# State scan of a sequence model: dt*u*B kept in PSUM, one channel chunk at a time

## The edit

The unit becomes the outer structure: four groups (half of the tokens, chunk of the channels), and in each the 16 states one after the other. B is spread into `Pbu` (two buffers in PSUM); VectorE multiplies it in place by `dtu`, and the scan reads the product from there. B and C are spread again for each group. `Pcb` and `Py` are single; `bu` in SBUF is gone. The product with silu(z) moves from VectorE to GpSimd for three groups of four. The loops have four states ahead of the repeated part instead of two.

```diff
-                dA, bu, hst, hc = twice("dA"), twice("bu"), twice("hst"), twice("hc")
-                cs = [sb(f"cs{p}", [128, NH], f32, on) for p in range(2)]
+                dA, hst, hc, cs = twice("dA"), twice("hst"), twice("hc"), twice("cs")
                 ym = u
-                Pbb, Pcb = ps("Pbb", [128, NH], f32, on), ps("Pcb", [128, NH], f32, on)
-                Py = [ps(f"Py{c}", [128, NH], f32, on) for c in range(CH)]
+                Pbu = [ps(f"Pbu{p}", [128, NH], f32, on) for p in range(2)]
+                Pcb, Py = ps("Pcb", [128, NH], f32, on), ps("Py", [128, NH], f32, on)
...
+                    def unit(g):
+                        def one(n, at, parity, place):
+                            if g == 0 and place == 0:
+                                spread(Pbu[0], 0, 0, 0, s_b)
+                                spread(Pcb, 1, 0, 0, s_c)
+                                spread(Pbu[1], 0, 1, 0, s_b)
+                            elif place != NS - 1:
+                                pe.wait_ge(s_h, at)
+                                spread(Pbu[1 - parity], 0, n + 1, g // CH, s_b)
...
+                            if place != NS - 1:
+                                pe.wait_ge(s_ccopy, at + 1)
+                                spread(Pcb, 1, n + 1, g // CH, s_c)
...
+                            if place == 1 and g:
+                                pe.wait_ge(s_skip, g)
+                            if place != 0:
+                                add_up(at - 1, 1 - parity, opens=place == 1)
+                            if place == NS - 1:
+                                add_up(at, parity)
+                        return one
...
                 @block.scalar
...
+                            if g or place is None or place > 1:
+                                act.wait_ge(s_h, at - 1)
+                            act.activation(dA[parity][:, :], dt[c][:, toks(h)], ACT.Exp,
                                            scale=acoef[:, bass.ds(n + c * NS, 1)]).then_inc(s_dA, 1)
+                            act.wait_ge(s_c, at + 1)
+                            if g or place is None or place > 1:
+                                act.wait_ge(s_hc, at - 1)
+                            act.activation(cs[parity][:, :], Pcb[:, :], ACT.Copy).then_inc(s_ccopy, 1)
...
                 @block.vector
...
-                            dve.tensor_tensor(bu[parity][c][:, :], dtu[c][:, toks(half[0])], Pbb[:, :], ALU.mult).then_inc(s_bu, 1)
-                        for c in range(CH):
-                            dve.wait_ge(s_dA, at * CH + c + 1)
-                            dve.wait_ge(s_bu, at * CH + c + 1)
-                            if not first:
-                                dve.wait_ge(s_hc, (at - 2) * CH + c + 1)
-                            dve.tensor_tensor_scan(hst[parity][c][:, :], dA[parity][c][:, :], bu[parity][c][:, :], 0.0,
+                            dve.tensor_tensor(Pbu[parity][:, :], dtu[c][:, toks(h)], Pbu[parity][:, :], ALU.mult).then_inc(s_bu, 1)
+                            dve.wait_ge(s_dA, at + 1)
+                            dve.wait_ge(s_bu, at + 1)
+                            if g or place is None or place > 1:
+                                dve.wait_ge(s_hc, at - 1)
+                            dve.tensor_tensor_scan(hst[parity][:, :], dA[parity][:, :], Pbu[parity][:, :], 0.0,
                                                    ALU.mult, ALU.add).then_inc(s_h, 1)
...
                 @block.gpsimd
...
+                            if g and place == 3:
+                                h, c = divmod(g - 1, CH)
+                                pool.wait_ge(s_skip, g)
+                                pool.tensor_tensor(ym[c][:, toks(h)], ym[c][:, toks(h)], zs[c][:, toks(h)],
+                                                   ALU.mult).then_inc(s_ym, 1)
+                            pool.wait_ge(s_ccopy, at + 1)
+                            pool.wait_ge(s_h, at + 1)
+                            if g or place is None or place > 1:
+                                pool.wait_ge(s_y, at - 1)
+                            pool.tensor_tensor(hc[parity][:, :], hst[parity][:, :], cs[parity][:, :], ALU.mult).then_inc(s_hc, 1)
```

More of the change, by code:

```diff
@@ L851, in mamba_scan, with units @@
             with ExitStack() as on:
-                (s_dtu, s_fresh, s_b, s_c, s_dA, s_bu, s_h, s_ccopy, s_hc, s_y, s_ym, s_ym0, s_skip, s_o, s_x) = (
-                    sem(f"v_{n}", on) for n in "dtu fresh b c dA bu h ccopy hc y ym ym0 skip o x".split())
+                (s_dtu, s_fresh, s_b, s_c, s_dA, s_bu, s_h, s_ccopy, s_hc, s_y, s_skip, s_ym, s_ymlast, s_o, s_x) = (
+                    sem(f"v_{n}", on) for n in "dtu fresh b c dA bu h ccopy hc y skip ym ymlast o x".split())
                 def twice(n):
-                    return [[sb(f"{n}{p}_{c}", [128, NH], f32, on) for c in range(CH)] for p in range(2)]
-                dA, bu, hst, hc = twice("dA"), twice("bu"), twice("hst"), twice("hc")
-                cs = [sb(f"cs{p}", [128, NH], f32, on) for p in range(2)]
+                    return [sb(f"{n}{p}", [128, NH], f32, on) for p in range(2)]
+                dA, hst, hc, cs = twice("dA"), twice("hst"), twice("hc"), twice("cs")
                 ym = u
-                Pbb, Pcb = ps("Pbb", [128, NH], f32, on), ps("Pcb", [128, NH], f32, on)
-                Py = [ps(f"Py{c}", [128, NH], f32, on) for c in range(CH)]
+                Pbu = [ps(f"Pbu{p}", [128, NH], f32, on) for p in range(2)]
+                Pcb, Py = ps("Pcb", [128, NH], f32, on), ps("Py", [128, NH], f32, on)
                 two = range(HALVES)
+                GROUPS = HALVES * CH
+                LAST = GROUPS * NS - 1
                 def toks(h):
                     return slice(h * NH, (h + 1) * NH)
[L868 to L873, removed]
+                def units(g, eng, one):
+                    for n in range(4):
+                        one(n, g * NS + n, n % 2, n)
+                    with eng.Fori(4, NS - 2, 2) as n:
                         for p in range(2):
-                            one(n + p, n + (h * NS + p), p, False, False, None)
-                    for p in range(2):
-                        one(NS - 2 + p, h * NS + NS - 2 + p, p, False, p == 1, None)
+                            one(n + p, n + (g * NS + p), p, None)
+                    for n in (NS - 2, NS - 1):
+                        one(n, g * NS + n, n % 2, n)
                 block = on.enter_context(nc.Block())
@@ L890, in add_up @@
                     def add_up(at, parity, opens=False):
-                        for c in range(CH):
[L892 to L919, removed]
-                        for k in range(0, NH, BANK):
[L921 to L925, removed]
+                        pe.wait_ge(s_hc, at + 1)
@@ new lines, in add_up @@
+                        for k in range(0, NH, BANK):
+                            last = pe.matmul(Py[:, k:k + BANK], ident[:, :], hc[parity][:, k:k + BANK], start=opens,
+                                             stop=True, skip_group_check=True)
+                        last.then_inc(s_y, 1)
+                    def unit(g):
[7 more added lines that the diff above has]
+                                spread(Pbu[1 - parity], 0, n + 1, g // CH, s_b)
+                            elif g + 1 < GROUPS:
+                                pe.wait_ge(s_h, at)
+                                spread(Pbu[1 - parity], 0, 0, (g + 1) // CH, s_b)
+                            else:
+                                pe.wait_ge(s_h, at)
+                                pe.wait_ge(s_ym, CH)
+                                output_projection(0, 0, BANK * HALVES, range(CH))
+                            if place != NS - 1:
+                                pe.wait_ge(s_ccopy, at + 1)
+                                spread(Pcb, 1, n + 1, g // CH, s_c)
+                            elif g + 1 < GROUPS:
+                                pe.wait_ge(s_ccopy, at + 1)
+                                spread(Pcb, 1, 0, (g + 1) // CH, s_c)
+                            if place == 1 and g:
[5 more added lines that the diff above has]
+                        return one
@@ L926, in output_projection @@
+                    def output_projection(h, start, stop, chunks):
+                        for k in range(start, stop, BANK):
+                            for c in chunks:
+                                last = pe.matmul(Pbu[h][:, k:k + BANK], mat("outp", c, 128), ym[c][:, h * NH + k:h * NH + k + BANK],
                                                  start=(c == 0), stop=(c == CH - 1))
+                        if CH - 1 in chunks:
                             last.then_inc(s_o, 1)
[L929 to L944, removed]
+                    for g in range(GROUPS):
+                        units(g, pe, unit(g))
+                    pe.wait_ge(s_ym, CH + 1)
+                    output_projection(1, 0, NH, (0,))
+                    for q in two:
```

(102 more changed lines are left out.)

## What the kernel has to compute

```python
def step(h, inp):
    dt_t, B_t, C_t, u_t = inp
    dA = jnp.exp(dt_t[:, :, None] * A)
    h = h * dA + (dt_t * u_t)[:, :, None] * B_t[:, None, :]
    y = jnp.einsum('bdn,bn->bd', h, C_t)
    return (h, y)
...
_, ys = jax.lax.scan(step, h0, seq)
y = jnp.transpose(ys, (1, 0, 2)) + u * D_param
y = y * jax.nn.silu(z)
return jnp.einsum('bsd,ed->bse', y, out_proj_w)
```

## The kernel as it stood

| what | before |
|---|---|
| time, median of 3 runs | 669.9 us |
| span of the profiled execution | 667.1 us |
| VectorE busy | 514.5 us (77%) |
| TensorE matmul busy | 493.0 us (74%) |
| ScalarE busy | 310.7 us (47%) |
| GpSimd busy | 280.2 us (42%) |
| scan on VectorE, 64 instructions | 206.8 us, mean 3270 ns |
| `bu` on VectorE, 64 instructions | 74.3 us, mean 1199 ns |
| `hc` on GpSimd, 64 instructions | 208.2 us, mean 3272 ns |

### Its profile

How to read it: one execution, slowest core, us unless ns; L and a number is a source line. 1 busy time by engine, 2 the same in 40 slices (tenths; PEclk the granted TensorE clock), 3 DMA queues, 4 the chain that set the end, 5 groups by cost and what they waited for, 6 DMA issues and landing times. The chain is left out here.

```text
span 667.1 us, 7136 instructions
## 1 busy us (share of the span) xinstructions
PE 493.0 (74%) x2211; PEld 235.7 (35%) x2211; DVE 514.5 (77%) x543; ACT 310.7 (47%) x381; POOL 280.2 (42%) x174
## 2 busy tenths in 40 slices
PE   4998999887266666555665555568967899999975
PEld 1584585332022222222222222223332354545531
DVE  2563564647999999999999999996577677888713
ACT  3538638865533333333323333320541455566646
POOL 1222023402677777777757777777760000000000
PEclk9998998999588888899788888888985898999988
DMA  3300000000000000000000000000054111222001
GB/s 99 123 0 2 0 1 2 0 0 0 1 0 0 0 0 0 0 0 0 0 0 0 0 0 0 0 1 0 16 134 140 48 36 46 53 53 62 13 1 63
DMA packets 12218, 14.89 MB, mean 22 GB/s; under 512 B 2481, under 2 KB 9505, under 8 KB 12066
## 3 DMA queue, kind: packets, MB, share of 16 engines
q1 hardware_dynamic: 8442, 11.64, 6.1%
q10 hardware_dynamic: 3752, 2.93, 1.5%
HBM read 9.94 MB, written 4.19 MB: 21 GB/s over the span
## 5 line engine op out<-in xcount | busy, mean ns | idle before, releaser
L1025 POOL TENSOR_TENSOR hc<-hst,cs 128x1024 f32<-128x1024 f32 x64 | 208.2, 3272 | 77.5 <-DVE hst L991 56.6
L991 DVE TENSOR_TENSOR_SCAN hst<-dA,bu 128x1024 f32<-128x1024 f32 x64 | 206.8, 3270 | 0.0
L894 PE MATMUL Py<-hc,ident 128*128 128x512 f32 x256 | 138.2, 690 | 4.5 <-POOL hc L1025 4.5
L886 PE MATMUL Pbb<-bc,sel 128*128 128x512 bf16 x64 | 23.6, 458 | 110.1 <-DVE bu L985 102.5
L1450 DVE TENSOR_REDUCE mx<-S 128x2 f32<-128x512 f32 x128 | 84.2, 685 | 25.1 <-PE S L1312 23.3
L954 ACT ACTIVATE dA<-dt,acoef 128x1024 f32<-128x1024 f32 x64 | 73.1, 1147 | 63.9 <-DVE hst L991 60.3
L1431 ACT ACTIVATE E<-S 128x1024 f32<-128x1024 f32 x64 | 65.2, 1023 | 64.5 <-PE S L1380 64.4
L894 PEld LDWEIGHTS Py<-hc,ident 128*128 128x128 f32 x256 | 58.6, 230 | 74.0 <-issue 59.9
L959 ACT ACTIVATE cs<-Pcb 128x1024 f32<-128x1024 f32 x32 | 32.7, 1023 | 108.6 <-POOL hc L1025 87.5
L985 DVE TENSOR_TENSOR bu<-dtu,Pbb 128x1024 f32<-128x1024 f32 x64 | 74.3, 1199 | 1.4 <-PE Pbb L886 1.4
L1312 PE MATMUL S<-kst,qst 67*128 67x256 bf16 x256 | 56.0, 307 | 9.0 <-DMA kst<-k_parts 7.1
(11 more groups left out here) (248 smaller groups left out, 692.6 us busy)
## 6 DMA issues: line engine op xcount, KB each, us to landing
w<-a_w SPq DMA_DIRECT2D x1, 1396.0 KB, 6.0
qst<-q_parts SPq DMA_DIRECT2D x14, 96.0 KB
kst<-k_parts SPq DMA_DIRECT2D x14, 96.0 KB
xT<-a_x SPq DMA_DIRECT2D x2, 512.0 KB, 7.6
out<-xT SPq DMA_DIRECT2D x4, 256.0 KB, 2.0
qst<-q_parts SPq DMA_DIRECT2D x14, 64.0 KB
kst<-k_parts SPq DMA_DIRECT2D x14, 64.0 KB
q_parts<-qpart SPq DMA_DIRECT2D x3, 256.0 KB, 2.3
```

The lines of the kernel that those rows point to most:

```text
L886: last = pe.matmul(out_[:, k:k + BANK], sel[:, bass.ds(n + which * NS, 1), :], bc[:, h * NH + k:h * NH + k + BANK], start=True, stop=True)
L894: last = pe.matmul(Py[c][:, k:k + BANK], ident[:, :], hc[parity][c][:, k:k + BANK], start=opens, stop=True, skip_group_check=True)
L991: dve.tensor_tensor_scan(hst[parity][c][:, :], dA[parity][c][:, :], bu[parity][c][:, :], 0.0, ALU.mult, ALU.add).then_inc(s_h, 1)
L1025: pool.tensor_tensor(hc[parity][c][:, :], hst[parity][c][:, :], cs[parity][:, :], ALU.mult).then_inc(s_hc, 1)
```

## Forecast, written ahead of the run

VectorE, never resting in the state scan, was taken as the bound: 64 units x (4.40 - 3.50) = 57.6 us off 669.9, plus 3 for TensorE's lower clock, less 3 for a shorter tail: 612 us, range 599 to 636.

## Measured

The edit saved 7.4% of the run time.

| what | before | after |
|---|---|---|
| time, median | 670.7 us (669.3 to 677.4, 4 runs) | 623.2 us (617.6 to 625.5, 4 runs) |
| span of the profiled execution | 667.1 us | 620.8 us |
| scan stage | 300.6 us | 250.6 us |
| last layer, unchanged code | 195.5 us | 199.2 us |

The ratio is 0.926, with a 95% interval of 0.919 to 0.933. The scan stage is counted from 171 us on, and ends where VectorE's first memset of the last layer starts (471.58 and 421.62 us). It lost 50.0 us, and the last layer, whose code is the same, took 3.7 us more in this execution.

A forecast was written before the change was run, and what follows sets the result against it.

The forecast's parts named there:

- The unit: State scan, VectorE: one product and one scan fall from 4.40 to 3.5 us, 57.6 us less over 64 units.
- a unit's 2.7 us on TensorE: State scan, TensorE: doubled spreads 0.87 us plus sum 1.8 us a unit at full clock, fitting beside VectorE.
- stretches at the lower clock: State scan: TensorE needs over 5 us a unit there and VectorE waits; 3 us added in all.
- the shorter tail: After the state scan's units: a shorter tail, 3 us taken off.
- The rival named: State scan: scan still excludes GpSimd or is slower from PSUM; about 4.7 us a unit, 690 us; chance of slower 0.05.

## Review

### Why the prediction was right, and 11 us too hopeful

**The cause.** The kernel is 47.5 us faster (670.7 to 623.2 us) because VectorE's scan and GpSimd's product no longer exclude each other. Before, about half of the scans took 4.44 us and the others 2.26; after, all 64 take 2.29, beside products of GpSimd that take 2.36 us every time. With the product put back into SBUF and everything else left as changed, the kernel took 689.5 us. With only half of the scans reading PSUM and the loops in their old order, it took 615.6 us. With GpSimd doing a quarter of its columns and VectorE untouched, it took 613.5 us in one execution. The new order of the loops is therefore not a source of the gain. It makes room in PSUM for the product, and it costs something itself (250.6 us in the scan stage, against 244.8 in the old order with half of the scans reading PSUM). The change also moves three products with silu(z) from VectorE to GpSimd, a term that the prediction left out. Before, two of them took VectorE 3.3 us each; with their skip terms (the part of u that is added to y) they made the stretch around them 4.6 us longer than two usual pairs. That move was not run by itself. It is not needed for the gain: the kernel of 615.6 us keeps these products on VectorE.

The Trainium skill, page "SBUF — State Buffer", section "SBUF: two separate sides", says that VectorE and GpSimd share one pair of ports as an exclusive lock, held for a whole instruction, and that a VectorE instruction with two SBUF inputs takes part in it against a GpSimd instruction that reads SBUF. The traces agree in both directions: GpSimd's product takes 4.16 to 4.18 us where a scan from SBUF is ahead of it and 2.36 us alone, and the scan takes 3.3 to 4.4 us where GpSimd is ahead and 2.26 us alone.

**The unit.** A unit is one state of one group, a product and a scan of 128x1024; a group is half of the tokens and half of the channels, with 16 units. The prediction read 4.40 us a unit before and estimated 3.5 us after, from 1.16 us for the product, 2.26 for the scan and a little for the one waiting on the other. The trace has 3.50 us outside the loops, and inside them 3.55 to 3.69 us on the mean of a group. The term was right; what it missed is 4.4 us over all units, from register work of the loop between product and scan. Before, two products and two scans alternated, and VectorE had no idle time ahead of any scan. Now the scan waits for the instruction just ahead of it, and work on registers between the two is exposed. The scan at 216.12 us, for one, started 0.19 us after its product, though its decay had been ready for 3.5 us. Written out, the loops lost these gaps and the scan stage fell from 250.6 to 246.8 us.

**TensorE.** The prediction said that a unit's 2.7 us on TensorE fits into VectorE's 3.5, and allowed 3 us for stretches at the lower clock. On average it fits, and the granted clock of the scan stage rose from 0.86 to 0.96. The step that failed is to take TensorE's work as evenly spread. At the end of each of the first three groups its in-order queue holds two sums, each of which waits for GpSimd, in front of a spread that VectorE needs. The timeline at the first joint:

```profile
228.82 1.21 DVE L982 TENSOR_TENSOR Pbu<-dtu,Pbu 128x1024 f32<-128x1024 f32 x1
...
230.12 2.29 DVE L987 TENSOR_TENSOR_SCAN hst<-dA,Pbu 128x1024 f32<-128x1024 f32 x1
231.44 1.98 PE L889 MATMUL Py<-hc,ident 128*128 128x512 f32 x4 [1.51 <-POOL hc L1021]
...
233.26 0.59 PE L882 MATMUL Pbu<-bc,sel 128*128 128x512 bf16 x2
...
233.90 1.23 DVE L982 TENSOR_TENSOR Pbu<-dtu,Pbu 128x1024 f32<-128x1024 f32 x1 [1.49 <-PE Pbu L882]
```

The buffer that the product at 233.90 needs was free from 228.91 us on, when the last scan of the group before ended. Yet the spread into it came at 233.26, behind a sum that could start only at 231.44, when GpSimd was done. VectorE stood 1.49 us. There are three such joints, 4.5 us. Behind the skip term TensorE stands once more: 2.7 us idle until VectorE has emptied `Py`, then four passes in 3.78 us instead of 1.98, at a granted clock of 0.50 from 238.7 to 242.5 us, the lower of the two levels. VectorE waits 1.21 us for it here and 0.69 us after the third joint:

```profile
237.42 1.26 DVE L967 SCALAR_TENSOR_TENSOR u<-u,cols,Py 128x1024 f32<-128x1024 f32 x1
...
238.73 3.78 PE L889 MATMUL Py<-hc,ident 128*128 128x512 f32 x4 [2.72 <-DVE u L967]
...
243.40 1.23 DVE L982 TENSOR_TENSOR Pbu<-dtu,Pbu 128x1024 f32<-128x1024 f32 x1 [1.21 <-PE Pbu L882]
```

Moving the last sum of a group behind the next spreads took VectorE's waits for TensorE from 8.1 to 2.4 us, and the scan stage from 250.6 to 245.0 us.

**The sum.** The prediction had -57.6 + 3 - 3 = -57.6 us against the 669.9 us then known, so 612 us. In the two traces: VectorE from its first product to the end of the last scan 285.2 us (172.26 to 457.44) before and 239.5 (171.78 to 411.28) after, so -45.7; from there to the last layer -3.8 (14.1 to 10.3), the shorter tail that was put at 3; the start -0.5; the last layer +3.7. That makes -46.3 us. The 64 units account for 281.3 us before (64 x 4.395) and 224 after (64 x 3.5), which is the forecast's 57 us. What lies between them was 3.9 us before (skip terms and products with silu(z), less the waits that fell away around them) and is 15.5 us after: 6.7 of waits for TensorE (8.1 less the 1.4 ahead of the very first product), 4.4 of loop gaps, 3.5 for three skip terms at 1.17 us each, and a small rest. The forecast held this part constant but for 3 us, and that is the step that was short. The last layer's 3.7 us comes on top: its code is the same, and in eight traces it took 189 to 206 us at granted clocks of 0.90 to 0.81, broadly longer at the lower clock. A shorter scan stage alone does not lengthen it: the old order with half of the scans from PSUM has a scan stage of 244.8 us and the shortest last layer of the eight, 189.1 us. What sets that clock stays open.

**The rival named.** The way to 690 us was that the scan goes on excluding GpSimd although one operand is in PSUM, since it still reads the decay and writes the state in SBUF. The change's trace rules it out, and also that the scan is slow from PSUM (2.29 us against 2.26). What the rival describes is what the product in SBUF brought: 4.72 us a unit, and 689.5 us.

### What to carry to other kernels

Look for an instruction of one shape with two durations. If VectorE and GpSimd have such pairs and one starts when the other ends, count the VectorE instructions with two tensor inputs in SBUF that fall beside GpSimd's work, and move one input of them to PSUM; the busy share of both engines overstates their work by the time they hold each other up. Only the overlaps that make the critical engine wait need it: here, every second scan was enough, without spreading anything twice. And when loops are reordered, walk through the joints between groups in every in-order queue, since the steady state can be right and the joints still cost a few microseconds.

### What the runs showed of the hardware

- An instruction that is held up counts as busy from its dispatch. The scan of 128x1024 float32 took 2.26 us alone and up to 4.44 us held; GpSimd's product took 2.36 us alone and 4.2 us held. VectorE was 100% busy in stretches where a quarter of its time was waiting.
- The scan runs at the same speed from PSUM (2286 ns) as from SBUF (2265 ns), and a product written in place into PSUM takes 1.21 to 1.22 us against 1.20 into SBUF (means of the groups).
- Inside a loop, VectorE's gap between the product and the scan that waits for it was mostly 0.18 to 0.31 us, against 0.09 us outside and with the loops written out (in the first group every second gap stayed at 0.09). The profile put much of this time down to ScalarE's `dA`, which had been ready 3.5 us earlier where it was looked at (212.59 against 216.12).
- TensorE had more work in the scan stage after (198 us of matmul busy in 251, against 185 in 301) and a higher mean granted clock, 0.96 against 0.86. In the old order with half the scans in PSUM it was 0.89, with 170 us in 245.
